# A graph layer and an expert layer: the normalization moved behind the x product, and multiplied range one-hots in three batches

## The edit

The normalization is written as a product with centred weights: layernorm(x) @ W = rstd * (x @ (W - column means of W)). W_gnn is fetched ahead of x. TensorE sums its columns with a matrix of ones, and the vector engine subtracts the mean. x itself is transposed, without statistics; the factor rstd is applied where the transposed adjacency is rounded and split, and the row statistics go there or to the end of the histogram. The first two x tiles are transposed ahead of the first group, the first x product runs ahead of the fourth batch, and the last x product is spread: one sixth within the last batch, two after it, three after the first transposes of `adj`. In the first three batches the three weight parts are multiplied into the range one-hots (40, 72 and 80 columns) in place of the source one-hots (128 columns), and `moving` gets room for the three parts. The fetch of w1 no longer waits, as `xn1` is gone. GpSimd's span checks and the loads of the sweep count come later.

Declarations of tiles and semaphores, most unchanged lines and the moved span checks are left out of the diff.

```diff
@@ -38,6 +38,9 @@
+
+NW = 3
+WS = max(WM, 3 * max(w for _, _, w in SHAPE[:NW]))
@@ -213,19 +213,18 @@
-        ROUND = {2: [("x", 0), ("x", 1)], 4: [("x", 2), ("hw", 0)], 5: [("x", 3)]}
+        ROUND = {0: [("x", 0), ("x", 1)], 2: [("x", 2)], 3: [("hw", 0)], 4: [("x", 3)]}
         for t in range(4, NT):
-            ROUND[2 * t - 1] = [("x", t)]
+            ROUND[2 * t - 2] = [("x", t)]
+        for t in range(1, 7):
+            ROUND[2 * t + 3] = [("hw", t)]
+
+        TAKE = {1: [("x", 0), ("x", 1)], 3: [("x", 2)], 4: [("hw", 0)]}
+        for t in range(3, NT):
+            TAKE[2 * t - 1] = [("x", t)]
         for t in range(1, 6):
-            ROUND[2 * t + 4] = [("hw", t)]
-
-        TAKE = {2: [("x", 0), ("x", 1)], 5: [("hw", 0), ("x", 2)]}
-        for t in range(3, NT):
-            TAKE[2 * t] = [("x", t)]
-        for t in range(1, 6):
-            TAKE[2 * t + 5] = TAKE.get(2 * t + 5, []) + [("hw", t)]
+            TAKE[2 * t + 4] = [("hw", t)]
         TAKEN = [u for q in sorted(TAKE) for u in TAKE[q]]
-        NORMALIZE = {1: [0, 1], 3: [2, 3], 5: [4], 7: [5], 9: [6], 11: [7]}
@@ -270,7 +269,7 @@
             for t in range(NT):
-                if t == 2:
+                if t == 0:
@@ -283,13 +282,12 @@
+            sp.dma_start(stage[1][:, :].rearrange("p (e a) -> p e a", e=E),
+                         w1.rearrange("e (p k) h -> p e (k h)", k=K)).then_inc(S["d_w1"], 16)
...
-
-            sp.wait_ge(S["tr_ready"], T.index(("x", NT - 1)) + 1)
-            sp.dma_start(stage[1][:, :].rearrange("p (e a) -> p e a", e=E),
-                         w1.rearrange("e (p k) h -> p e (k h)", k=K)).then_inc(S["d_w1"], 16)
@@ -420,8 +419,8 @@
-                act.wait_ge(S["d_wg"], 16)
                 for k in ks:
+                    act.wait_ge(S["wg_mid"], k + 1)
@@ -448,18 +447,20 @@
-            def normalize(t):
-
-                act.wait_ge(S["norm_ready"], 1 if t < 2 else 2 if t < 4 else 3)
-                if t >= 2:
-                    act.wait_ge(S["tr_ready"], T.index(("x", t - 2)) + 1)
-                act.activation(xn1[:, t % 2, :], x_sb[:, t, :], ACT.Identity, scale=rstd[:, t:t + 1],
-                               bias=bias_n[:, t:t + 1]).then_inc(S["xn_done"], 1)
...
                     act.wait_ge(S["parts_done"], 1)
+                if b < NW:
+                    w = SHAPE[b][2]
+                    act.wait_ge(S["mov_ready"], CHUNK_OF[b * BT + BT - 1] + 1)
+                    if b >= 2:
+                        act.wait_ge(S["grp_done"], LAST[b - 2] + 1)
+                    for i in range(BT):
+                        ins = act.activation(moving[:, (b * BT + i) % MR, 2 * w:3 * w], statn[:, b, 0, i, 0:w], ACT.Copy,
+                                             scale=w_res[:, 1, b * BT + i:b * BT + i + 1])
+                    ins.then_inc(S["rest_done"], 1)
+                    return
@@ -476,20 +477,14 @@
                     act.copy(offs[:, :], base8[0:1, :]).then_inc(S["offs_done"], 1)
-                    roots(0)
-                if q == 1:
-                    roots(1)
-                if q == 4:
-                    roots(2)
-                for t in NORMALIZE.get(q, []):
-                    normalize(t)
-                if q == 1:
-                    gnn_weight_rounded(range(K))
...
                     remainder(use)
-                if q == 12:
+                if q == 1:
+                    gnn_weight_rounded(range(K))
+                if q == 14:
+                    roots(0)
@@ -504,12 +499,19 @@
-            hw_round(6)
...
                         act.wait_ge(S["cb_done"], u[1] + 1)
-                    round_hi(u, aTh[:, u[1], :], tbank(u)[:, :])
+                    if u in (("a", 0, 0), ("a", 2, 0), ("a", 4, 0)):
+                        act.wait_ge(S["rstd_done"], 1 + u[1] // 2)
+                    act.wait_ge(S["tr_ready"], T.index(u) + 1)
+                    act.activation(aTh[:, u[1], :], tbank(u)[:, :], ACT.Copy, scale=rstd[:, u[1]:u[1] + 1])\
+                       .then_inc(S["tr_hi"], 1)
+                    if u == ("a", 1, 0):
+                        roots(1)
+                    if u == ("a", 3, 0):
+                        roots(2)
@@ -621,12 +623,20 @@
                 t_begin(("x", t))
-                pe.wait_ge(S["xn_done"], t + 1)
-                v = xn1[:, t % 2, :].rearrange("r (k p) -> r k p", k=K)
+                pe.wait_ge(d_x[t], 16)
+                v = x_sb[:, t, :].rearrange("r (k p) -> r k p", k=K)
...
+
+            def column_sums():
+
+                pe.wait_ge(S["tr_done"], 1)
+                pe.wait_ge(S["d_wg"], 16)
+                for k in range(K):
+                    ins = pe.matmul(bank[7][:, :], ones[:, :], stage[0][:, k * D:(k + 1) * D], start=k == 0, stop=k == K - 1)
+                ins.then_inc(S["wg_sum"], 1)
@@ -647,23 +657,29 @@
                     if t == 0:
-                        pe.wait_ge(S["wg_lo"], K)
+                        pe.wait_ge(S["edge_copied"], 2)
...
                 for m in (2 * sixth, 2 * sixth + 1):
-                    k = m // 3
-                    a, w = ((nTh, wgh), (nTl, wgh), (nTh, wgl))[m % 3]
+
+                    k, term = (m // 3, m % 3) if t else (m // 2, m % 2) if m < 2 * K else (m - 2 * K, 2)
+                    if t == 0 and term == 0:
+                        pe.wait_ge(S["wg_hi"], k + 1)
+                    if t == 0 and term == 2:
+                        pe.wait_ge(S["wg_lo"], k + 1)
+                    a, w = ((nTh, wgh), (nTl, wgh), (nTh, wgl))[term]
...
-            BETWEEN = {1: [(0, None), (1, None)], 3: [(0, i) for i in range(6)] + [(2, None)]}
-            for t in range(1, NT - 1):
-                BETWEEN[2 * t + 2] = [(t, 0), (t, 1), (t, 2)] + ([(t + 2, None)] if t + 2 < NT else [])
-                BETWEEN[2 * t + 3] = [(t, 3), (t, 4), (t, 5)]
+            BETWEEN = {2: [(2, None)]}
+            for t in range(1, NT):
+                BETWEEN[2 * t + 1] = [(t, 0), (t, 1), (t, 2)] + ([(t + 2, None)] if t + 2 < NT else [])
+                BETWEEN[2 * t + 2] = [(t, 3), (t, 4), (t, 5)]
+            BETWEEN[NB - 1] = [(NT - 1, 0)]
@@ -677,12 +693,20 @@
+            column_sums()
+            x_transposes(0)
+            x_transposes(1)
...
                 step, w = SHAPE[q][1:]
+                if t0 == 3 * BT:
+                    for sixth in range(6):
+                        x_product(0, sixth)
...
                     pe.wait_ge(S["add_done"], g - HB + 1)
+                if q < NW and t0 % BT == 0:
+                    pe.wait_ge(S["onehot_done"], q + 1)
@@ -692,19 +716,21 @@
                         first, fresh = (t - t0) * step, w - step if part == 0 and t > t0 and step else w
+                        hot = onehot[:, q, t % BT, :] if q < NW else statn[:, q % 3, part, t % BT, :]
+                        off = part * w if q < NW else 0
...
                             if a < b:
-                                ins = pe.matmul(bank[2 + g % HB][:, first + a:first + b], statn[:, q % 3, part, t % BT, :],
-                                                moving[:, t % MR, a:b], start=part == 0 and t == t0,
+                                ins = pe.matmul(bank[2 + g % HB][:, first + a:first + b], hot,
+                                                moving[:, t % MR, off + a:off + b], start=part == 0 and t == t0,
...
                 between(q, t0 % BT // size)
-                if q == 12 and t0 % BT == 0:
+                if q == 14 and t0 % BT == 0:
...
-            for sixth in range(6):
-                x_product(NT - 1, sixth)
+            x_product(NT - 1, 1)
+            x_product(NT - 1, 2)
@@ -737,6 +763,8 @@
             a_transposes(("a", 1, 0))
+            for sixth in range(3, 6):
+                x_product(NT - 1, sixth)
@@ -903,10 +931,11 @@
                 r = slice(*ROOTS[i])
-                link(v.reciprocal(rstd[:, r], std[:, r]))
-                if i in (0, 1, 2):
-                    v.scalar_tensor_tensor(bias_n[:, r], mv[:, r, 0], -1.0, rstd[:, r], ALU.mult, ALU.mult)\
-                        .then_inc(S["norm_ready"], 1)
+                if i < 3:
+                    v.reciprocal(rstd[:, r], std[:, r]).then_inc(S["rstd_done"], 1)
+                    v.wait_ge(S["rstd_done"], i + 1)
+                else:
+                    link(v.reciprocal(rstd[:, r], std[:, r]))
@@ -943,11 +972,22 @@
+                w = (w0_2, w1_2)[part]
+                if b < NW:
+                    n = SHAPE[b][2]
+                    if part == 0:
+                        v.wait_ge(S["mov_ready"], CHUNK_OF[b * BT + BT - 1] + 1)
+                        if b >= 2:
+                            v.wait_ge(S["grp_done"], LAST[b - 2] + 1)
+                    v.tensor_tensor(as_pairs(moving[:, b * BT % MR:b * BT % MR + BT, part * n:(part + 1) * n]),
+                                    as_pairs(statn[:, b, 0, :, 0:n]),
+                                    w[:, b * BT:(b + 1) * BT, :].unsqueeze(2).broadcast_to([P, BT, n // 2, 2]), ALU.mult)\
```

(97 more changed lines are left out.)

## The computation

```python
# x (1024, 512) f32; src, dst, edge_weight: 16384 edges, dst sorted
x = x + relu(segment_sum(edge_weight[:, None] * (layernorm(x) @ W_gnn)[dst], src) + bias)
x = x + ffn(layernorm(x))      # 16 experts of width 32, weights tw from a grouped top-2 routing:
# out = sum_e tw[:, e] * ((silu(xf @ W1[e]) * (xf @ W3[e])) @ W2[e])
# layernorm(x) = (x - mean) / sqrt(var + 1e-5), no scale and no bias
```

## Where the time went without the edit

| | before |
|---|---|
| median of 3 runs | 217.48 us (217.38 to 218.02) |
| the profiled execution | 217.56 us, span 215.8 us |
| busy TensorE / weight loads | 193.8 us (90%) / 156.5 us |
| busy vector engine / ScalarE / GpSimd | 147.3 / 97.7 / 37.6 us |
| granted TensorE clock, mean | 0.999 |
| HBM read / written | 6.80 / 2.10 MB |

### One profiled run, no edit

One profiled execution on the slowest core, in us unless ns is written; L12 is line 12 of the kernel. 1 busy time (PEld: TensorE's weight loads), 2 busy tenths in 40 slices (PEclk: granted clock), 3 DMA queues, 4 the chain that ended last, 5 costly groups with the idle time before them and its releaser, 6 DMA issues.

```text
span 215.8 us, 3460 instructions
## 1 busy us (share of the span) xinstructions
PE 193.8 (90%) x1227; PEld 156.5 (73%) x1227; DVE 147.3 (68%) x321; ACT 97.7 (45%) x236; POOL 37.6 (17%) x94
## 2 busy tenths in 40 slices
PE   2323699999999998999999999999999999999993
PEld 1113578788888786888888888688886788786882
DVE  7997998999997843333329895789727896155222
ACT  7848889999999422424220012251224710132100
POOL 8650000000000028994000000860000000000000
PEclk9999999999999999999999999999999999999999
DMA  4940330000002300050000000000000002200022
GB/s 173 383 122 2 102 97 0 3 0 3 2 3 80 116 6 0 6 192 0 0 0 3 0 0 0 0 3 0 0 0 0 5 0 97 97 0 3 0 97 97
DMA packets 5969, 9.12 MB, mean 42 GB/s; under 512 B 1344, under 2 KB 1728, under 8 KB 5952
## 3 DMA queue, kind: packets, MB, share of 16 engines
q1 hardware_dynamic: 5808, 8.83, 12.1%
q10 hardware_dynamic: 144, 0.07, 0.1%
HBM read 6.80 MB, written 2.10 MB: 41 GB/s over the span
## 4 chain that ended last, share of the span: by engine, by line
PE 85%; DVE 11%; issue 1%; ACT 1%; DVEq 0%
PE bank L601 21%; PE bank L732 21%; PE bank L657 11%; PE bank L697 11%; PE bank L818 10%; PE bank L725 3%; DVE statn L951 2%; PE bank L762 2%; DVE stats L978 2%; PE bank L803 1%; PE bank L627 1%; DVE wgl L964 1%; DVE onehot L941 1%; DVE moving L999 1%; PE bank L773 1%
## 5 line engine op out<-in xcount | busy, mean ns | idle before, releaser
L467 ACT ACTIVATE statn<-onehot,w_res 128x128 bf16<-128x128 bf16 x128 | 39.4, 409 | 0.5 <-DVE onehot L941 0.3
L697 PE MATMUL bank<-moving,statn 128*128 128x72 bf16 (+19 forms) x464 | 33.9, 226 | 5.7 <-DVE moving L999 4.9
L697 PEld LDWEIGHTS bank<-moving,statn 128*128 128x128 bf16 x464 | 27.3, 104 | 14.0 <-DVE moving L999 7.5
L732 PE MATMUL bank<-hwh,aTh 128*128 128x512 f32 x64 | 26.0, 407 | 1.0 <-DVE aTl L913 1.0
L913 DVE TENSOR_TENSOR aTl<-bank,aTh 128x512 fp32r<-128x512 f32 x16 | 10.5, 688 | 22.2 <-ACT aTh L396 22.2
L732 PE MATMUL bank<-hwl,aTh 128*128 128x512 f32 x64 | 25.1, 393 | 0.0
L732 PE MATMUL bank<-hwh,aTl 128*128 128x512 f32 x64 | 24.9, 390 | 0.0
L951 DVE TENSOR_TENSOR statn<-onehot,w 128x1024 bf16<-128x1024 bf16 x32 | 21.4, 697 | 0.1
L396 ACT CAST aTh<-bank 128x512 fp32r<-128x512 f32 x16 | 8.9, 587 | 23.3 <-PE bank L725 23.2
L992 DVE TENSOR_TENSOR adj<-adj,bank 128x272 f32 (+15 forms) x35 | 15.2, 435 | 3.8 <-PE bank L697 3.2
L529 ACT ACTIVATE silu<-bank 128x512 f32<-128x512 f32 x8 | 4.8, 598 | 25.3 <-PE bank L601 25.3
(11 more groups left out here) (164 smaller groups left out, 388.0 us busy)
## 6 DMA issues: line engine op xcount, KB each, us to landing
x_sb<-in_x_dram SPq DMA_DIRECT2D x8, 256.0 KB, 6.5
out_dram<-y_sb SPq DMA_DIRECT2D x8, 256.0 KB, 2.0
stage<-in_L_gnn_W_dram SPq DMA_DIRECT2D x1, 1024.0 KB, 6.1
stage<-in_L_ffn_W_dram SPq DMA_DIRECT2D x1, 1024.0 KB, 5.1
biasb<-in_L_gnn_bias_dram SPq DMA_DIRECT2D x1, 256.0 KB, 5.2
dst_i<-in_dst_dram ACTq DMA_DIRECT2D x1, 64.0 KB, 2.2
src_i<-in_src_dram SPq DMA_DIRECT2D x1, 64.0 KB, 2.0
ew<-in_edge_weight_dram SPq DMA_DIRECT2D x1, 64.0 KB, 2.0
```

What stands on the lines that cost most here:

```text
L467: ins = act.activation(statn[:, b % 3, 2, i, :], onehot[:, b, i, :], ACT.Copy, scale=w_res[:, 1, b * BT + i:b * BT + i + 1])
L697: ins = pe.matmul(bank[2 + g % HB][:, first + a:first + b], statn[:, q % 3, part, t % BT, :], moving[:, t % MR, a:b], start=part == 0 and ...
L732: ins = pe.matmul(abank(("gnn", t))[:, :], a[:, cb, s * P:(s + 1) * P], bb[:, cb, :], start=first and m == 0, stop=last and m == 2)
```

## On the chip

Faster: a run takes 3.8% less time than it did.

| | before | after |
|---|---|---|
| median | 217.75 us (217.38 to 218.03, 4 runs) | 209.03 us (208.82 to 210.26, 4 runs) |
| ratio to before | | 0.9615, 95% interval 0.9579 to 0.9652 |
| profiled execution, span | 217.56 us, 215.8 us | 210.26 us, 208.5 us |
| busy TensorE | 193.8 us (90%) | 196.9 us (94%) |
| busy vector engine / ScalarE | 147.3 / 97.7 us | 147.8 / 92.8 us |

The change made the kernel 8.4 us faster by the ratio (0.0385 of 217.75), 8.7 us by the medians. The traced execution of after took 210.26 us, the longest of its four, so the two traces show 7.3 us of it.

The account below looks back on a forecast made before the run. The prediction took the vector engine and TensorE to share the limit, the full vector engine capping the histogram's gain. It summed 217.5 - 5.8 (histogram) - 1.0 (end) = 210.7 us, range 208.3 to 213.6.

Parts of the forecast that it names:

- The vector engine's stream is 3.4 us earlier at the fourth batch: Start: with statistics and ScalarE's normalizing wait gone, the vector engine's stream reaches the fourth batch 3.4 us earlier, later batches 4.8 us.
- the prediction's terms: Vector engine's early stream: loses 4.3 us statistics, about 2 us wait, 1 us narrower parts; gains 2.5 us centring, 1.4 us chain.
- 1.4 us for the new chain of sums, centring and rounding: Start: allowance of 1.4 us for the new chain of sum, centring, rounding and remainder, set against the vector engine's savings.
- The narrower one-hot parts, 1 us: Early batches, vector engine: the six multiplied parts get narrower, put at 1 us saved.
- The first x product leaves the stretch, 4.0 us on TensorE: Fourth batch: the product's 2.53 and 1.46 us move into TensorE's idle time; with the earlier start TensorE alone allows 7.4 us.
- The vector engine allows only 5.8 us at the end of the histogram: Histogram: the full vector engine limits the gain to 4.8 us plus about 1 us late, 5.8 us in all.
- the 1 us that was counted: Late histogram: about 1 us more gain allowed because the vector engine already waits there at times.
- The last x product spread over the first wait of the graph product, net 1.0 us: Graph product's start: three sixths, about 1.4 us, fill TensorE's wait; less covered last additions cost 0.5 us; net 1.0 us gained.
- The late statistics fit beside the graph product: Graph product: the row statistics moved there fit beside its matmuls; no cost was counted.
- The strongest way to the other side: Start and graph product: slow f32 sums delay the vector engine 6 us or more, late statistics 2 us; about 218.5 us; slower 0.04.

## Afterwards

### Why the prediction was right, and where its sizes were off

The prediction was 210.7 us with a range of 208.3 to 213.6, and faster. Measured were 209.03 us, down from 217.75. The main cause: TensorE's gapless stretch, which goes from the fourth batch to the graph product, begins earlier and holds less work, since the row statistics left the vector engine's early stream and the first x product runs before the stretch. With the statistics put back early the kernel took 212.92 us, 2.9 us of the gain lost; with the first x product put back among the fourth batch's groups it took 213.50 us, 3.8 us lost. Each loss is uncertain by about 1.1 us, and the new order of the fetches was not tried alone.

- The vector engine's stream is 3.4 us earlier at the fourth batch, since statistics and the wait for normalized rows leave it. Nearly right in size, but by luck: two misses cancelled. The fourth batch's one-hots are ready 3.3 us earlier (24.4 against 27.7 us). Up to them the vector engine was busy 4.7 us less (19.6 against 24.3 us), where the prediction's terms make 2.8 less; and it was idle 1.4 us more (4.8 against 3.4), where they make 0.6 less. TensorE took up the batch only 2.7 us earlier on the chain (25.09 against 27.78), as it was still at the first x product.
- Within that sum, 1.4 us for the new chain of sums, centring and rounding. Mis-sized: the four f32 column sums took 6.25 us and the vector engine waited 2.92 us behind them. With one sum of four the kernel took 207.84 us, 1.8 us less.
- The narrower one-hot parts, 1 us. Mis-sized twice over: the six parts took 2.4 us in place of 4.6 in the vector engine's timelines, but with full-width parts in all batches the kernel took 209.93 us, a ratio only 0.0006 higher, and its fourth batch began 0.4 us later after the sums. The rest falls into the vector engine's wait for TensorE.
- The first x product leaves the stretch, 4.0 us on TensorE. Right; putting it back cost 3.8 us. What the prediction did not see is why it cost 4.0 us: TensorE ran at half rate at the head of the stretch of before (0.42 us a matmul), later 0.23. At 0.23 its twelve matmuls would take 2.8 us, an estimate. So some 1.2 us of the 4.0, and 0.6 us of the first group of that batch, were gained because the changed kernel enters the stretch at full rate; no run shows that part alone.
- The vector engine allows only 5.8 us at the end of the histogram. This is the step that failed. The first transposes of the adjacency begin 8.3 us earlier on the chain (73.10 against 81.38 us), 1.4 us of which are the three sixths moved behind them, so 6.9 us came through. TensorE's own terms are 2.7 us of start, 4.0 of x product, 0.4 of transposes of x and 0.6 of the first group at full rate (0.54 against 1.10 us), 7.7 in all. Of the 0.8 us between them, 0.34 are idle time of TensorE between 60 and 75 us; where the rest went was not looked for. A full vector engine was read as a limit of the stretch. It was full and still in time: from 25 to 60 us TensorE had no gap while the vector engine was busy 34.43 of 35 us. And it had more room late than the 1 us that was counted: in before it was idle 2.1 of the 15 us from 60 to 75. The slack was small, though: with the statistics back in its early stream TensorE was busy only 8.60 of the 9 us from 31 to 40.
- The last x product spread over the first wait of the graph product, net 1.0 us. The trace agrees: in one piece, the graph product began 1.0 us later and a wait of 1.18 us was back. The times show 0.5 us, less than their uncertainty.
- The late statistics fit beside the graph product. Nearly: from its first matmul to the end it took 133.0 us, against 132.6 before and 132.5 with the statistics put back early, so they cost some 0.5 us.

The strongest way to the other side, f32 sums long enough to hold the vector engine by 6 us and more, was true in its mechanism and came to 2.92 us.

### What to carry to other kernels

An engine that is 98% busy beside another at 100% need not be the limit: look for idle time of the other that ends on it, and count how far it is ahead. In a start that waits on a slow stream, order the follower's independent work ahead of the wait, and count what stays in the dense stretch, not what is busy in all. Before work is moved, compare one instruction's duration at the head of the stretch with its later duration, as a clock column alone can hide that it runs at half rate.

### What the hardware showed that was not expected

- TensorE ran at half rate in before until about 31 us (0.42 us for an fp32r matmul of 512 columns, later 0.23) while the record of the granted clock read 1.00. In the traces of this case the column showed 0.50 only after the full rate had once been reached. In the changed kernel that was during the column sums, at about 13 us.
- A column sum in plain f32, 128x512, is two instructions, which followed each other at 0.85 us at half rate, 1.7 us a sum; an fp32r matmul of the same size at half rate took 0.42 us. Four sums took 6.2 to 6.8 us in the traces, the last part of them at full rate.
- The clock fell to 0.50 for some 3 us after an idle time of 1.83 us; with that time filled it stayed at 1.00, and the kernel took 209.63 us, no difference that can be told. Where TensorE was left idle for another 3.29 us after such a fall, the clock stayed at 0.50 until past 30 us.
- The start of the sums on W's landing varied between traces from 7.38 to 8.17 us. This fetch now heads the chain, so that its variation is open to reach the time.
